# Inverse deviations of two norms moved from GpSimd to ScalarE, and every engine's order drawn anew

## The edit

`invert_std` of norms 3 and 4 (indices 2 and 3) leaves GpSimd for ScalarE, as logarithm of variance plus epsilon and exponential of -0.5 times that, for all batches. For norms 1 and 2 it stays on GpSimd, which now adds epsilon itself; `add_eps` on VectorE is gone. The lists of all four engines and the tables of PSUM banks are replaced by new ones. The arithmetic of all else is as before.

```diff
                 def invert_std(b, n):
 
+                    pool.wait_ge(averaged[n], b + 1)
+                    nc.gpsimd.tensor_scalar(var_eps[b][:], moments[b][:, :, 1], EPS, None, ALU.add).then_inc(var_ready[n], 1)
                     pool.wait_ge(var_ready[n], b + 1)
                     nc.gpsimd.tensor_tensor(inv_std[b][:], var_eps[b][:], mhalf[:], ALU.pow).then_inc(inv_done[n], 1)
...
+                def invert_std(b, n): 
+
+                    if b == 0:
+                        act.wait_ge(eps_ready, 1)
+                    act.wait_ge(averaged[n], b + 1)
+                    nc.scalar.activation(log_var[b][:], moments[b][:, :, 1], ACT.Ln, bias=eps_col[:, 0:1]).then_inc(
+                        log_done[n], 1)
+                    act.wait_ge(log_done[n], b + 1)
+                    nc.scalar.activation(inv_std[b][:], log_var[b][:], ACT.Exp, scale=-0.5).then_inc(inv_done[n], 1)
...
-                def add_eps(b, n): 
-
-                    dve.wait_ge(averaged[n], b + 1)
-                    nc.vector.tensor_scalar(var_eps[b][:], moments[b][:, :, 1], EPS, None, ALU.add).then_inc(var_ready[n], 1)
```

ScalarE's list from the end of batch 1's exponentials on (before, then after):

```diff
-                exps(2, 0, 3); exps(2, 1, 0); exps(2, 1, 1); exps(2, 1, 2); exps(2, 1, 3); invert_denominators(1)
-                keep_turned(0, 0); keep_residual(0, 0); gelu_table(); hidden_act(0, 0, 0); hidden_act(0, 0, 1)
-                exp_table(); invert_denominators(2); exps(3, 0, 0); exps(3, 0, 1); exps(3, 0, 2); exps(3, 0, 3)
-                exps(3, 1, 0); keep_turned(1, 0); exps(3, 1, 1); keep_residual(1, 0); exps(3, 1, 2); exps(3, 1, 3)
-                keep_turned(0, 1); gelu_table(); hidden_act(1, 0, 0); keep_turned(2, 0); keep_column(0, 0)
-                keep_residual(2, 0); hidden_act(1, 0, 1); slant(0, 0); exp_table(); invert_denominators(3)
-                hop_exps(0, 0); gelu_table(); hidden_act(2, 0, 0); hidden_act(2, 0, 1); second_input(0)
-                keep_turned(1, 1); keep_turned(3, 0); keep_column(1, 0); keep_residual(3, 0); keep_column(0, 1)
-                slant(1, 0); hidden_act(3, 0, 0); slant(0, 1); hidden_act(3, 0, 1); keep_turned(2, 1); exp_table()
...
+                keep_prepared(); exps(1, 1, 3); invert_denominators(0); keep_turned(0, 0); keep_residual(0, 0)
+                gelu_table(); hidden_act(0, 0, 0); hidden_act(0, 0, 1); exp_table(); invert_denominators(1)
+                exps(2, 0, 0); exps(2, 0, 1); exps(2, 0, 2); exps(2, 0, 3); exps(2, 1, 0); exps(2, 1, 1); exps(2, 1, 2)
+                exps(2, 1, 3); keep_turned(0, 1); exps(3, 0, 0); exps(3, 0, 1); exps(3, 0, 2); exps(3, 0, 3)
+                keep_turned(1, 0); exps(3, 1, 0); exps(3, 1, 1); exps(3, 1, 2); exps(3, 1, 3); keep_residual(1, 0)
+                invert_denominators(2); invert_denominators(3); gelu_table(); hidden_act(1, 0, 0); hidden_act(1, 0, 1)
+                keep_column(0, 0); slant(0, 0); keep_turned(2, 0); keep_residual(2, 0); keep_turned(3, 0)
+                keep_residual(3, 0); hidden_act(2, 0, 0); hidden_act(2, 0, 1); hidden_act(3, 0, 0); hidden_act(3, 0, 1)
+                exp_table(); hop_exps(0, 0); keep_turned(1, 1); keep_column(1, 0); slant(1, 0); keep_turned(2, 1)
...
+                invert_std(0, 2); second_input(3); keep_turned(0, 2); keep_column(3, 1); invert_std(1, 2); slant(2, 1)
+                keep_residual(0, 1); hidden_act(0, 1, 0); slant(3, 1); keep_turned(1, 2); hop_exps(2, 1)
+                keep_residual(1, 1); hop_exps(3, 1); hidden_act(0, 1, 1); hidden_act(1, 1, 0); hidden_act(1, 1, 1)
+                invert_std(2, 2); invert_std(3, 2); keep_turned(2, 2); keep_residual(2, 1); keep_turned(3, 2)
+                keep_residual(3, 1); invert_std(0, 3); invert_std(1, 3); hidden_act(2, 1, 0); hidden_act(2, 1, 1)
+                hidden_act(3, 1, 0); hidden_act(3, 1, 1); invert_std(2, 3); invert_last_std()
```

VectorE's list around the masks of batches 2 and 3, and what follows them (after):

```diff
+                    add_max(3); mask(2, 0, 0); mask(2, 0, 1); statistics(1, 0); normal(0, 1); average(1, 0)
+                    mask(2, 1, 0); normal(1, 0); mask(2, 1, 1); mask_rest(2, 0, 0, more); mask_rest(2, 0, 1, more)
+                    mask(3, 0, 0); mask(3, 0, 1); mask_rest(2, 1, 0, more); mask(3, 1, 0); mask_rest(2, 1, 1, more)
+                    mask(3, 1, 1); spread_denominators(2); mask_rest(3, 0, 0, more); mask_rest(3, 0, 1, more)
+                    mask_rest(3, 1, 0, more); mask_rest(3, 1, 1, more); spread_denominators(3); normalize(2)
+                    normalize(3); statistics(2, 0); average(2, 0); statistics(3, 0); average(3, 0); normal(2, 0)
+                    normal(3, 0); slope(0, 0); hide_edges(0, 0); statistics(1, 1); average(1, 1); normal(1, 1)
```

TensorE's list in the same stretch (after):

```diff
+                    values(3, 0, 0, more); values(3, 0, 1, more); values(3, 1, 0, more); values(3, 1, 1, more)
+                    hidden(1, 0, 0); hidden(1, 0, 1); attention_sum(2); attention_sum(3); front_wh(0, 0)
+                    pe.wait_ge(hid_act[0], 3)
+                    ff_sum(1, 0, 0); front(0, 0); turn(2, 0); ff_sum(1, 0, 1); turn(3, 0); hidden(2, 0, 0)
```

More of the change, by code:

```diff
@@ L63 @@
           ("bv", (R, D), F32), ("w_v", (D, R * D), F32), ("rows", (NROWS, D), F32), ("w_late", (D, W_END), F32)]
-Q_BANK = (0, 4, 2, 3)
+Q_BANK = (0, 0, 2, 6)
 K_FIRST_BANK = 1
[L67 to L82, removed]
+V_BANK = (4, 7, 6, 0)
+FLAG_BANK, PREP_BANK, BIAS_BANK = 4, 5, 6
+TURN_MAX_BANK = (5, 2, 3, 7)
+S_BANK = (((0, 2, 3, 4), (1, 5, 6, 7)), ((5, 0, 1, 3), (4, 1, 2, 0)),
+          ((4, 5, 0, 1), (5, 4, 3, 6)), ((4, 5, 1, 0), (0, 1, 5, 7)))
+T_BANK = (((4, 7, 3, 5), (3, 6, 7, 4)), ((0, 2, 5, 1), (5, 2, 0, 4)),
+          ((5, 1, 0, 4), (0, 7, 1, 2)), ((2, 3, 7, 0), (3, 6, 1, 5)))
+MIX_BANK = (3, 2, 4, 3)
+SUM_BANK = ((7, 6, 6, 4), (3, 5, 1, 4), (5, 1, 6, 0), (2, 5, 6, 2))
+TURN_BANK = ((7, 2, 6, 4), (1, 6, 6, 6), (5, 1, 6, 6))
+HID_BANK = (((6, 4), (5, 1), (6, 1), (4, 6)),
+            ((2, 3), (1, 5), (0, 2), (5, 5)))
+WH_BANK = ((3, 3, 2, 0), (5, 4, 6, 4))
+FRONT_BANK = ((1, 1, 1, 1), (4, 1, 0, 5))
+BACK_BANK = (5, 6, 6, 0)
+LAST_BANK = 0
 def build(nc, a, out):
@@ L136, in build @@
         stats, moments = each("stats", [128, NC, 6]), each("moments", [128, NC, 2])
-        var_eps, inv_std = each("var_eps", [128, NC]), each("inv_std", [128, NC])
+        var_eps, log_var, inv_std = each("var_eps", [128, NC]), each("log_var", [128, NC]), each("inv_std", [128, NC])
         ff_in, hop_first, hop_second = (each(n, [128, N]) for n in ("ff_in", "hop_first", "hop_second"))
@@ L172, in build @@
         hop0_mm, second_in, stored, scaled = (sem(n) for n in ("hop0_mm", "second_in", "stored", "scaled"))
-        last_mm, last_counted, last_averaged, last_scaled, last_ln, last_inv, last_normed, eps_ready = (sem(n) for n in (
-            "last_mm", "last_counted", "last_averaged", "last_scaled", "last_ln", "last_inv", "last_normed", "eps_ready"))
+        eps_ready, log_done = sem("eps_ready"), sems("log_done", 4)
+        last_mm, last_counted, last_averaged, last_scaled, last_ln, last_inv, last_normed = (sem(n) for n in (
+            "last_mm", "last_counted", "last_averaged", "last_scaled", "last_ln", "last_inv", "last_normed"))
         def x_t(b):
@@ L411, in _ @@
[L411 to L415, removed]
+                exps(1, 0, 0); exps(1, 0, 1); exps(1, 0, 2); exps(1, 0, 3); exps(1, 1, 0); exps(1, 1, 1); exps(1, 1, 2)
@@ L690, in program @@
                     pe.wait_ge(exp_done, 3)
-                    pe.wait_ge(max_added, 2)
+                    pe.wait_ge(wo_ready, 1)
                     scores_t(0, 1)
                     pe.wait_ge(v_ready, 4)
-                    pe.wait_ge(wo_ready, 1)
-                    scores(2, 0)
+                    scores_t(1, 0)
                     pe.wait_ge(exp_done, 5)
-                    more_values(more); values(0, 0, 0, more)
-                    pe.wait_ge(exp_done, 7)
-                    prepare(); values(0, 0, 1, more)
@@ L731, in program @@
[L731 to L736, removed]
+                    more_values(more); values(0, 0, 0, more); values(0, 0, 1, more); values(0, 1, 0, more)
@@ new lines, in program @@
+                    pe.wait_ge(exp_done, 11)
+                    scores_t(1, 1); values(0, 1, 1, more)
+                    pe.wait_ge(exp_done, 13)
+                    prepare()
+                    pe.wait_ge(exp_done, 14)
+                    values(1, 0, 0, more); values(1, 0, 1, more)
+                    pe.wait_ge(exp_done, 16)
+                    scores(2, 0); attention_sum(0)
+                    pe.wait_ge(s_max, 18)
+                    scores(2, 1); values(1, 1, 0, more); values(1, 1, 1, more)
@@ new lines, in program @@
+                    pe.wait_ge(s_max, 22)
+                    scores(3, 0); turn(0, 0); turn_max(2); hidden(0, 0, 0)
+                    pe.wait_ge(s_max, 25)
+                    hidden(0, 0, 1)
+                    pe.wait_ge(s_max, 28)
+                    scores(3, 1)
+                    pe.wait_ge(max_added, 3)
+                    ff_sum(0, 0, 0); ff_sum(0, 0, 1)
+                    pe.wait_ge(s_max, 31)
```

(152 more changed lines are left out.)

76 lines of the change are left out of this document (11 added, 65 removed).

## What the kernel has to compute

```
q, k = x Wq + bq, x Wk + bk          (8 heads of 16)
attn = softmax(q k^T / 4)
out  = sum over r of (attn * (adj == r)) (x Wv[r] + bv[r])
x    = ln(x + out Wo + bo) * g1 + beta1                  norm 1 (index 0)
x    = ln(x + gelu(x W1 + b1) W2 + b2) * g2 + beta2      norm 2 (index 1)
```

```
twice:  Wh = h W;  e = leaky(Wh a1 + (Wh a2)^T, 0.2)
        h = softmax(where(adj > 0, e, -9e15), axis=1) Wh
h = ln(x + h) * g + b                                    norm 3 (index 2)
h = ln(h + relu(h F1 + c1) F2 + c2) * g + b              norm 4 (index 3)
```

## The kernel as it stood

| | before |
|---|---|
| time, median of 3 runs | 115.92 us (115.58 to 116.11) |
| time of the profiled execution | 115.32 us |
| its span, slowest core (all: 111.8 to 113.5) | 113.5 us |
| TensorE busy | 102.5 us, 90% |
| VectorE busy | 92.1 us, 81% |
| ScalarE busy | 76.6 us, 67% |
| GpSimd busy | 33.8 us, 30% |
| share of TensorE in the chain that ended last | 57% |

### One profiled run, no edit

How to read it: one execution, slowest core, us unless ns; L and a number is a source line. 1 busy time by engine, 2 the same in 40 slices (tenths; PEclk the granted TensorE clock), 3 DMA queues, 4 the chain that set the end, 5 groups by cost and what they waited for, 6 DMA issues and landing times.

```text
span 113.5 us, 2583 instructions; the slowest of 8 cores (111.8 to 113.5 us)
## 1 busy us (share of the span) xinstructions
PE 102.5 (90%) x976; PEld 78.2 (69%) x976; DVE 92.1 (81%) x262; ACT 76.6 (67%) x178; POOL 33.8 (30%) x43
## 2 busy tenths in 40 slices
PE   6999999999799999999999999995989999999800
PEld 6877577665375444697566989983858969989700
DVE  5549996999999799989975994697997899676440
ACT  4127996847476596195899897799669697475410
POOL 3050499999950500002250022202020220230200
PEclk9999999999999999999999999999999999999996
DMA  3999963000000000000000000000000000101020
GB/s 95 197 142 406 326 117 138 0 6 0 0 3 6 3 0 6 0 0 0 6 0 0 6 0 0 0 0 0 3 0 6 0 3 0 46 0 49 30 78 5
DMA packets 2992, 4.75 MB, mean 42 GB/s; under 512 B 288, under 2 KB 1696, under 8 KB 2976
## 3 DMA queue, kind: packets, MB, share of 16 engines
q1 hardware_dynamic: 2976, 4.54, 14.9%
HBM read 4.02 MB, written 0.52 MB: 40 GB/s over the span
## 4 chain that ended last, share of the span: by engine, by line
PE 57%; DVE 15%; ACT 11%; DMA 6%; issue 4%; POOL 1%; SPq 1%; DVEq 0%; ACTq 0%
PE bank L615 12%; PE bank L545 8%; PE bank L628 7%; DMA adj_in<-in_adj_t 6%; PE bank L521 6%; DVE neg_max L854 4%; PE bank L597 3%; DVE probs_one L882 3%; ACT q_eo L385 3%; PE bank L493 3%; PE bank L569 3%; ACT q_eo L282 2%; PE bank L670 2%; PE bank L449 2%; PE bank L651 2%
## 5 line engine op out<-in xcount | busy, mean ns | idle before, releaser
L265 POOL TENSOR_TENSOR inv_std<-var_eps,mhalf 128x2 f32<-128x2 f32 x15 | 12.2, 813 | 61.1 <-DVE var_eps L932 61.1
L330 ACT ACTIVATE probs<-bank 128x512 f32<-128x512 f32 x32 | 16.9, 603 | 7.4 <-PE bank L521 6.2
L854 DVE TENSOR_REDUCE neg_max<-bank 128x2 f32<-128x512 f32 x32 | 20.0, 680 | 1.5 <-PE bank L493 1.5
L882 DVE SCALAR_TENSOR_TENSOR probs_one<-codes,probs 128x1024 f32<-128x1024 int8 x16 | 19.2, 1224 | 0.2 <-issue 0.2
L366 ACT ACTIVATE hid<-bank,first 128x256 f32<-128x256 f32 x32 | 13.2, 471 | 6.2 <-PE bank L615 6.1
L615 PE MATMUL bank<-ff_in,w_late 128*128 128x256 f32 x64 | 16.6, 389 | 0.1
L628 PE MATMUL bank<-w_late,hid 128*128 128x128 f32 x112 | 14.2, 275 | 0.0
L628 PEld LDWEIGHTS bank<-w_late,hid 128*128 128x128 f32 x112 | 13.4, 192 | 0.1
L615 PEld LDWEIGHTS bank<-ff_in,w_late 128*128 128x128 f32 x64 | 11.1, 190 | 2.5 <-issue 0.4
L938 DVE TENSOR_SCALAR norm<-bank,moments,inv_std 128x128 f32<-128x128 f32 x24 | 8.7, 403 | 3.4 <-POOL inv_std L265 3.2
L545 PE MATMUL bank<-probs,v_two 128*32 128x256 f32 x128 | 10.2, 389 | 0.3 <-DVE probs_one L882 0.2
(11 more groups left out here) (110 smaller groups left out, 188.6 us busy)
## 6 DMA issues: line engine op xcount, KB each, us to landing
adj_in<-in_adj_t SPq DMA_DIRECT2D x4, 256.0 KB, 7.5
w_late<-in_w_late SPq DMA_DIRECT2D x2, 512.0 KB, 9.8
w_late<-in_w_late SPq DMA_DIRECT2D x1, 578.0 KB, 8.6
x_rest<-in_x_rest SPq DMA_DIRECT2D x1, 384.0 KB, 3.6
out<-norm SPq DMA_DIRECT2D x3, 128.0 KB, 2.6
first<-in_first SPq DMA_DIRECT2D x1, 271.0 KB, 2.7
wv<-in_w_v SPq DMA_DIRECT2D x2, 128.0 KB, 7.7
bvb<-in_bv SPq DMA_DIRECT2D x1, 256.0 KB, 10.7
```

Source lines behind the costliest of these rows:

```text
L265: nc.gpsimd.tensor_tensor(inv_std[b][:], var_eps[b][:], mhalf[:], ALU.pow).then_inc(inv_done[n], 1)
L330: nc.scalar.activation(probs[:, 4 * c + p, :], bank[T_BANK[b][c][p]][:, :], ACT.Exp).then_inc(exp_done, 1)
L854: nc.vector.tensor_reduce(neg_max[:, b, c, :].rearrange("p (g j s) -> p g j s", j=2, s=DH)[:, p, :, 0], bank[S_BANK[b][c][p]][:, :].rearra ...
L882: nc.vector.scalar_tensor_tensor(out=by_head(probs_one[:, both, :]), in0=here, scalar=1.0, in1=src, op0=ALU.is_equal, op1=ALU.mult).then_i ...
```

## Forecast, written ahead of the run

The prediction took TensorE, busy 90% of the span, to bound the kernel. It summed 115.9 less 0.9 for earlier masks, less about 0.6 for shorter norm waits, plus 0.8 for later hops: 115.2 us, range 113.4 to 117.3.

## Timing with the edit

The kernel now needs 1.1% more time.

| | before | changed |
|---|---|---|
| time, median of 4 runs | 115.98 us | 117.20 us (116.96 to 117.99) |
| ratio to before | | 1.0112, 95% interval 1.0061 to 1.0163 |
| span of the profiled execution, slowest core | 113.5 us | 115.3 us |
| mean span of its eight cores | 112.5 us | 113.8 us |
| TensorE, VectorE, ScalarE, GpSimd busy | 102.5, 92.1, 76.6, 33.8 us | 102.1, 91.6, 76.9, 29.8 us |

What follows compares the result with a forecast made beforehand.

Steps and rivals of the forecast that it cites:

- the net of masks and postponed work: Around the last masks: masks end near 58.4 instead of 61.2 us, about 4.3 us of TensorE work postponed, net 0.9 us earlier.
- the 0.6 us for shorter waits for norms 3 and 4 near the end: Near the kernel's end: shorter waits for norms 3 and 4 were to save about 0.6 us.
- The step on hops that start later: First hop's exponentials of batch 0 follow all gelus, near 73 instead of 65.7 us; later hops add 0.8 us.
- strongest way to a loss: Around 75 to 85 us only VectorE's hop work feeds TensorE, idling 2 us more: 117.3 us; chance of slower 0.31.

Runs made afterwards that it cites:

- the run with the old lists and the badly placed pair: The kernel before, lists and bank tables kept, with all the new arithmetic, ScalarE's `invert_std(1, 3)` placed behind `keep_residual(3, 1)`: 116.70 us, ratio 1.0069.

## Looking back

### Why the prediction was wrong

The forecast was 115.2 us and faster, with a range up to 117.3; measured were 117.2 us and slower by 1.1%.

The main cause of the measured outcome is the new lists of calls with their new tables of PSUM banks (no run took these two apart), not the moved arithmetic. With the old lists and tables and all of the new arithmetic (logarithm and exponential on ScalarE for norms 3 and 4, epsilon on GpSimd for norms 1 and 2) the kernel took 115.85 us, 0.9992 of the kernel before (0.9960 to 1.0024); with the new lists it takes 1.0112 of it (1.0061 to 1.0163). The stretch from the first value product (the first product of masked probabilities with values, near 22 us) to the start of the last sum leaves out the loading, and in it the cores of each of these kernels agree within 0.4 us. There the kernel before took 83.16 us, the old lists with the new arithmetic 83.25 us, and the new lists 84.17 us.

The step that failed was the net of masks and postponed work. The prediction said that VectorE would end the masks near 58.4 instead of 61.2 us, 2.8 us earlier, that TensorE would then have about 4.3 us of work left that it had done before, and that "net it could end 0.9 us earlier if it idled no more than before". The first input was right and the second near: counted from the first value product, as a mean of eight cores, the masks ended 2.79 us earlier, and TensorE had 3.4 us more work left. But 2.8 us gained less 4.3 us postponed is a loss of 1.5 us, and by the measured values a loss of 0.6 us; with 0.4 us more idling behind the masks it is the 1.0 us that the stretch grew. The condition could not hold either: if 4.3 us of work leave a part that gets only 2.8 us shorter, TensorE idles more in it. It did, 2.20 us beside the masks instead of 1.47. The prediction does not show how it came to 0.9 us. An earlier end comes out if the idle time behind the masks (2.2 us before) is left out of the new sum and stays in the old one: 58.4 + 44.2 + 4.3 = 106.9 us, against an end at 107.55 us.

Behind the masks TensorE is the limit for most of the time: it was busy 15.97 of 16.03 us right behind them and 14.12 of 14.15 us at the end, with 17.49 of 20 us between. So work that isn't done beside the masks is paid in full later.

A second term had nothing to come out of, the 0.6 us for shorter waits for norms 3 and 4 near the end. In the kernel before TensorE was busy 12.53 of the 12.55 us ahead of the end of its last sum, so VectorE's waits there cost nothing. In the old lists the whole arithmetic gave nothing (0.9992), although VectorE had 2.5 us of additions less. Inside the new lists the pairs on ScalarE do help: with these norms back on GpSimd, in the new lists, the kernel took 118.06 us, ratio 1.0170 (1.0134 to 1.0206), and the stretch 85.20 instead of 84.17 us. That 1.0 us only offsets a loss that the new lists would otherwise make larger.

The step on hops that start later (0.8 us) was right in its mechanism and too large: the first hop's exponential of batch 0 starts at 73.07 us, forecast near 73, and TensorE idles 2.51 instead of 2.19 us between 75 and 95 us, 0.3 us more. The prediction's strongest way to a loss named 117.3 us, near the measured time, but by 2 us more idling of TensorE between 75 and 85 us; there it grew from 1.96 to 2.43 us only. That this number was met is luck, since the cause was another.

Three readings of the trace of the changed kernel looked like causes and were not. TensorE's wait of 0.85 us for the value weights at the start: with the weights made first the kernel took 117.14 us, ratio 1.0084 (1.0054 to 1.0113), and the stretch behind it was as long as in the changed kernel, since a copy on ScalarE held the same scores. With that copy moved forward too the stretch was still 84.01 us. VectorE's wait of 0.91 us for GpSimd at 51.7 us: with that norm one mask later the wait moved along and the kernel took 117.56 us, and 117.31 us with both moves together. Epsilon on GpSimd: with it back on VectorE the kernel took 117.41 us, ratio 1.0129 (1.0087 to 1.0172).

What stays open is which calls of the new lists cost. The runs that moved single calls of the new lists gained 0.2 us of the stretch at most. One thing the trace shows and no run tested: in the changed kernel the first six masks stand in one row (first line), while GpSimd turns codes into hiding biases beside most of them (18.73 to 29.47 us). The second line has five masks in a row later on, the third TensorE's longest idle time beside the masks:

```profile
20.89 8.35 DVE L897 SCALAR_TENSOR_TENSOR probs_one<-codes,probs 128x1024 f32<-128x1024 int8 x6
53.22 5.76 DVE L897 SCALAR_TENSOR_TENSOR probs_one<-codes,probs 128x1024 f32<-128x1024 int8 x5
32.97 1.13 PE L610 MATMUL bank<-w_late,mixed 128*128 128x128 f32 x8 [0.91 <-DVE mixed L927]
```

The first six took 1.39 us each, the later five 1.15 us each, so VectorE lost about 1.4 us. In the kernel before only one of the first four masks was longer, by 0.2 us. VectorE works without a pause from there to the step that TensorE then waits 0.91 us for. That may be the larger part of the cause; it is argued, not shown.

### What to carry to other kernels

When a reordering lets one engine finish its phase sooner, count what the engine that limits the next phase still has to do at that moment, in both kernels and by the same measure, idle time in or out on both sides, and from a mark that both share. Time gained is the earlier start less the work postponed. Where a change comes with new arithmetic and a new order, run the new arithmetic in the old order first: it splits the outcome at once, but every moved call needs a place in its engine's list, and one bad place (2.20 us of waiting, 0.6 us of the stretch in the end) can look like a cost of the arithmetic. And a wait that a chain of waits names is worth a run only after asking what else ends just behind it.

### What the runs showed of the hardware

GpSimd's smallest instructions depend on what VectorE does beside them. The addition of epsilon on 128 x 2 numbers took 0.22 us by itself and 1.10 us when it was issued beside a mask; the power took 0.71 us and 1.54 us. From the run with the old lists and the badly placed pair, GpSimd first and then VectorE at the same times:

```profile
52.02 0.22 POOL L267 TENSOR_SCALAR var_eps<-moments 128x2 f32<-128x2 f32 x1 [12.62 <-DVE moments L940]
52.32 0.71 POOL L269 TENSOR_TENSOR inv_std<-var_eps,mhalf 128x2 f32<-128x2 f32 x1
...
56.74 1.10 POOL L267 TENSOR_SCALAR var_eps<-moments 128x2 f32<-128x2 f32 x1 [2.59 <-DVE moments L940]
57.92 1.54 POOL L269 TENSOR_TENSOR inv_std<-var_eps,mhalf 128x2 f32<-128x2 f32 x1
```

```profile
52.23 0.67 DVE L926 TENSOR_TENSOR mixed<-bank,denom_r 128x512 f32<-128x512 f32 x1
56.57 2.32 DVE L896 SCALAR_TENSOR_TENSOR probs_one<-codes,probs 128x1024 f32<-128x1024 int8 x2
```

At 52 us VectorE read a PSUM bank; at 56.57 us two masks began, which read codes and probabilities, both in SBUF. The Trainium skill, SBUF — State Buffer, section SBUF: two separate sides, says that VectorE and GpSimd share a pair of ports as an exclusive lock, which a VectorE instruction with two SBUF inputs takes for its whole length against a GpSimd one that reads SBUF. The trace agrees with that rule: the addition ended at 57.84 us, about when the first mask of 1.2 us did, and the power at 59.46 us, 0.57 us behind the second. So two GpSimd instructions in a row can meet two masks: addition and power took 2.72 us from start to end there and 1.01 us at 52 us. In the old lists that cost the kernel little or nothing (0.9992 with all of the arithmetic, 1.0040 with epsilon alone on GpSimd).

ScalarE's logarithm and exponential on the same 128 x 2 numbers took 0.28 to 0.32 us and 0.20 us in all seven places of the changed kernel, 0.51 to 0.54 us from start to end. No mask ran beside them, so no run shows what they take beside one.
